# Attention values times scores: the eight matmuls of a chunk change their order between the two halves of PSUM

### What is the reference?

```python
q = (elu(q) + 1.0) / sqrt(E);  k = elu(k) + 1.0
memory = cumsum(einsum('blhe,blhf->blhef', k * lam**-t, v), axis=1)
k_sum  = cumsum(k * lam**-t, axis=1)
num = einsum('blhe,blhef->blhf', q * lam**t, memory)
den = einsum('blhe,blhe->blh',  q * lam**t, k_sum)[..., None] + 1e-5
out = num / den
```

### What was edited?

The two loops around line 855 are exchanged: the half `u` becomes the inner one and `j` the outer one. So the eight matmuls go lower, upper, lower, upper, and so on, instead of four lower and then four upper. Operands, output addresses, start flags, waits and the semaphore on the eighth matmul are the same, and nothing else in the program is touched.

```diff
@@ -848,10 +848,10 @@
                     need(eng, "p_done", b.count(NC, c + 1))
-                    for u in range(2):
-                        outs = po[u * HC:(u + 1) * HC, 0:H * E1].rearrange("p (g j e) -> p g j e", g=2, j=4)
-                        values = vm[:, b.par, u, c, :, :].rearrange("p g (j e) -> p g j e", j=4)
-                        for j in range(4):
+                    for j in range(4):
+                        for u in range(2):
+                            outs = po[u * HC:(u + 1) * HC, 0:H * E1].rearrange("p (g j e) -> p g j e", g=2, j=4)
+                            values = vm[:, b.par, u, c, :, :].rearrange("p g (j e) -> p g j e", j=4)
                             mm = eng.matmul(outs[:, :, j, :], P[:, c % 2, u, j, :], values[:, :, j, :],
                                             start=(c == 0 and u == 0 and j == 0), stop=(j == 3), skip_group_check=True)
                     mm.then_inc(S["o_ps"], 1)
```

### What did one profiled run look like?

How to read it: one execution, slowest core, us unless ns; L and a number is a source line. 1 busy time by engine, 2 the same in 40 slices (tenths; PEclk the granted TensorE clock), 3 DMA queues, 4 the chain that set the end, 5 groups by cost and what they waited for, 6 DMA issues and landing times.

```text
span 1022.7 us, 21522 instructions
## 1 busy us (share of the span) xinstructions
PE 776.5 (76%) x6361; PEld 649.9 (64%) x6361; DVE 641.7 (63%) x2137; ACT 517.8 (51%) x1034; POOL 367.5 (36%) x341
## 2 busy tenths in 40 slices
PE   4599999999999999999998300027877687767662
PEld 4488988889888888888886300015655565555551
DVE  3478888888799787987887488853333233323220
ACT  0656677667766676667765565623222222222220
POOL 7122111121112111211111100026777777787874
PEclk9799999999999999999999655558777777778887
DMA  3000111021101111111101100023444444444432
GB/s 106 1 25 17 44 60 52 25 59 43 59 16 58 43 58 35 40 58 43 58 16 36 55 1 0 0 68 65 76 77 84 68 73 78 83 71 81 74 57 23
DMA packets 70493, 50.78 MB, mean 50 GB/s; under 512 B 10240, under 2 KB 66816, under 8 KB 70432
## 3 DMA queue, kind: packets, MB, share of 16 engines
q1 hardware_dynamic: 50976, 36.38, 12.2%
q0 software_dynamic: 19456, 13.74, 9.7%
HBM read 29.86 MB, written 20.23 MB: 49 GB/s over the span
## 4 chain that ended last, share of the span: by engine, by line
PE 48%; issue 17%; DVE 10%; POOL 9%; DMA 8%; ACT 6%; DVEq 1%; POOLq 0%; SPq 0%; ACTq 0%
DMA f<-token_rows,idx 7%; PE ps L819 6%; PE po L933 5%; PE pa L767 5%; PE pa L792 4%; POOL out_dram L552 4%; PE po L855 4%; ACT qb L633 3%; POOL f L542 3%; PE pst L833 3%; PE pa L799 2%; PE pc L889 2%; PE po L846 2%; PE pa L925 1%; PE pa L917 1%
## 5 line engine op out<-in xcount | busy, mean ns | idle before, releaser
L552 POOL DMA_INDIRECT out_dram<-tqk,idx x96 | 154.3, 1607 | 48.1 <-issue 38.6
L542 POOL DMA_INDIRECT f<-token_rows,idx x96 | 96.5, 1006 | 85.6 <-issue 76.9
L933 PE MATMUL po<-qb 114*128 114x128 f32 (+1 forms) x576 | 111.8, 349 | 5.3 <-ACT qb L720 5.2
L767 PE MATMUL pa<-wc,xT 128*128 128x128 f32 x768 | 104.0, 280 | 6.9 <-DMA wc<-in_L_tok_kernel_dram 6.0
L819 PE MATMUL ps<-qb,kd 128*128 128x256 f32 x384 | 101.2, 386 | 3.3 <-ACT qb L633 2.4
L933 PEld LDWEIGHTS po<-qb 114*128 114x128 f32 (+1 forms) x576 | 97.4, 248 | 8.9 <-ACT qb L720 7.4
L767 PEld LDWEIGHTS pa<-wc,xT 128*128 128x128 f32 x768 | 97.0, 196 | 7.9 <-issue 7.1
L506 POOL TENSOR_TENSOR wnorm<-wnorm,expo 128x6 f32<-128x6 f32 x16 | 21.2, 1323 | 223.5 <-DVE wnorm L1026 210.5
L855 PE MATMUL po<-vm,P 128*64 128x34 f32 x1536 | 83.6, 224 | 0.0
L917 PE MATMUL pa<-ident,f 128*128 128x128 f32 (+2 forms) x96 | 21.9, 350 | 79.6 <-DMA f<-token_rows,idx 79.5
L855 PEld LDWEIGHTS po<-vm,P 128*64 128x64 f32 x1536 | 81.8, 137 | 0.0
(11 more groups left out here) (234 smaller groups left out, 1981.7 us busy)
## 6 DMA issues: line engine op xcount, KB each, us to landing
token_rows<-row SPq DMA_DIRECT2D x16, 480.0 KB, 3.1
xT<-in_x_cols_dram SPq DMA_DIRECT2D x17, 388.0 KB, 3.6
out_dram<-h SPq DMA_DIRECT2D x16, 384.0 KB, 2.6
kd<-in_L_ffn_W_up_dram SPq DMA_DIRECT2D x32, 170.5 KB
qb<-in_L_ffn_W_down_dram SPq DMA_DIRECT2D x32, 114.0 KB
xr<-in_x_rows_dram SPq DMA_DIRECT2D x17, 192.0 KB, 3.0
qb<-in_L_ffn_W_down_dram SPq DMA_DIRECT2D x32, 56.5 KB
f<-token_rows,idx POOLq DMA_INDIRECT x96, 2.7
```

Of the source, the lines that this page charges most:

```text
L542: eng.indirect_dma_start(out=xg[0:n, e.par, t, :], out_offset=None, in_=rows[:, :], in_offset=bass.IndirectOffsetOnAxis(ap=idx[0:n, e.k, t ...
L552: eng.indirect_dma_start(out=out_rows, out_offset=bass.IndirectOffsetOnAxis(ap=idx[0:n, e.k, t:t + 1], axis=0), in_=yw[0:n, e.par, t, :], ...
L767: eng.matmul(dst, xT[:, b.par, a:a + C], wc[:, t, :], start=(t == 0), stop=False)
L933: mm = eng.matmul(p_dn[0:n, t * D:(t + 1) * D], act[:, e.par, k, SLOT0[t]:SLOT0[t] + n], wdn[:, e.k, k, :], start=(k == 0), stop=(k == 2))
```

### How fast was the old version?

| | us |
|---|---|
| median of 3 runs | 1027.42 |
| lowest, highest | 1026.72, 1028.7 |
| the profiled execution | 1024.46 |
| its span in the trace | 1022.7 |
| attention stage, all three batches interleaved | about 60 to 560 |
| threshold search | about 565 to 690 |
| experts | about 690 to 1010 |

### What was predicted before the run?

PE's throughput was taken to bound the attention stage. Savings of 1.3 (chunk 2), 8.0 (chunks 3 and 4) and 2.3 (chunk 5), less 0.6, gave 11.0 us: 1027.4 to 1016.4 us, range 1011 to 1024.5.

### Faster or slower?

New time over old: 0.9906, so faster.

| | before | after |
|---|---|---|
| median of 4 runs, us | 1028.06 | 1018.40 |
| lowest, highest | 1026.72, 1029.58 | 1016.02, 1018.96 |
| profiled execution, us (span) | 1024.46 (1022.7) | 1018.69 (1017.0) |

The ratio is 0.9906, with a 95% interval from 0.9889 to 0.9923: the changed kernel is about 9.7 us faster (7.9 to 11.4).

What follows compares the result with a forecast made beforehand.

Steps and rivals of the forecast that it cites:

- One chunk: Line 855's sixteen weight loads in a chunk take 0.61 us instead of 0.86, 0.25 us less.
- Chunks 0 and 1 keep nothing: Behind chunk 1, PE waits at S 3 for ACT's `qb`; the saving becomes a longer wait: 0 us.
- Chunk 2 keeps 0.08 us: Behind chunk 2, PE's transposes need DVE's `hn`; 0.25 us shrinks to 0.08, 1.3 us in 16 batches.
- Chunks 3 and 4 keep all: Behind these chunks other engines leave room or follow PE, so each keeps 0.25 us: 8.0 us in 16 batches.
- Chunk 5 keeps it in passes without a turn: Kept where the loop does not turn, lost to the `tsum` wait after a turn: nine batches at 0.25, 2.3 us.
- The sum: Over the attention stage's chunks, 11.6 us less about 0.6 for the last two batches: 11.0 us saved.
- Passes: Passes of the attention loop become about 0.8 us shorter without a turn, about 0.6 with one.
- No effect: Rival, 8%: line 855's fast middle is something else, or another engine's chain takes the gain; time 1027 us.
- slower: Rival, 5%: each switch between line 855's column halves costs up to 0.09 us; time 1037 to 1062 us.
- A larger step with both halves at work: Part of a 14% rival: line 855's load step rises to some 0.04 us, 0.12 saved per chunk; time 1022 us.
- More being kept: Rival, 6%: DVE's and ACT's work behind S 3 starts earlier than thought; time 1007 to 1012 us.
- Experts and search keep their length: Outside the attention stage, the experts and search stages were to take as long as before.

Runs made afterwards that it cites:

- the run with chunks 0 to 2 alone: Kernel before, with the halves alternating in chunks 0, 1 and 2 of each batch only: ratio 0.9996 to the kernel before.
- the run with both bars gone and four and four: Kernel before, halves not alternating, two of four second-half `qb` copies made earlier and DVE making `hn` ahead of P of chunk 3: ratio 0.9973.
- two and two: Kernel before, with line 855's matmuls ordered two lower, two upper, two lower, two upper in all chunks: ratio 0.9925.
- early `qb`: Changed kernel, with two of the four copies of the second half of `qb` moved to where ACT is idle: ratio 0.9874 to the kernel before.
- chunks 3 to 5: Kernel before, with the halves alternating in chunks 3, 4 and 5 of each batch only: ratio 0.9922 to the kernel before.

### Why was the prediction right?

- **One chunk.** Forecast 0.61 us of loads instead of 0.86; measured 0.61. The step between two loads, 0.058 us in each half and half of that on average with both at work, was read from the trace of before and holds. That the step would be 0.03 throughout is not so: the loads come in pairs, 0.007 us apart, a pair every 0.058 us. The Trainium skill, "TensorE: Matmul & The Clock Gate", Part 3, has weight loads overlap matmuls in flight only across row groups; here the row groups are the same, sixteen loads of 0.138 us pass in 0.61 us instead of 0.86 through nothing but the order of the halves, so on this point the measurement decides against it. The Trainium skill's "TensorEngine Tiling (Array Packing)", Tiling Modes, says that different tiles can execute weight loads and matmuls in parallel. With that these traces agree.
- **Chunks 0 and 1 keep nothing.** Right, by the wait of 0.53 us and by the run with chunks 0 to 2 alone.
- **Chunk 2 keeps 0.08 us.** Too much: 31.72 against 31.69 us a pass is 0.03, and the run with chunks 0 to 2 alone has 0.04. The mis-sized term is the handover. I took 0.04 us, from `qb` to PE. From `hn` to PE's load it is 318.05 - 317.92 = 0.13 after, and 323.72 - 323.60 = 0.12 before. PE already started almost as early as it could, without waiting for `hn`, as the run with both bars gone and four and four shows. That is 0.8 us of the sum.
- **Chunks 3 and 4 keep all.** Right: 0.51 us a pass.
- **Chunk 5 keeps it in passes without a turn.** Right: 0.26 us there, and the floor of 13.85 us behind a turn shows that it is the turn that takes it elsewhere. The count of nine batches came out, but not as reckoned: of the six waits in the earlier trace rows five stand behind a turn, the sixth ahead of the first chunk, and the last batch has nothing behind its chunk 5.
- **The sum.** 11.0 forecast, 9.7 measured in the whole and 9.0 in the stage. With 0.03 for chunk 2 it would have been 10.2. The sum has no term for the clock, which it took to stay at 1.00 through the stage. In the trace of after it fell twice, for an estimated 2.7 us, and in the trace of before not at all. Without these the stage would have been shorter by about 11.7 us. So the nearness of 9.7 to 11.0 is in part luck: a loss that the sum did not have stands against a gain that is, without that loss, some 1.5 us above its corrected terms. Where these 1.5 us come from was not followed.
- **Passes.** 0.8 us shorter without a turn: 0.80. With one, about 0.6 forecast. The means of the five are 33.86 and 33.50 us, 0.37 apart; without the third of each, in which the clock fell after the change, 0.63. They vary by as much, so that is a weak check.
- **The rivals.** No effect and slower are out. A larger step with both halves at work did not come: the loads end when forecast. More being kept was possible only with the two bars away, as the later runs show.
- **Experts and search keep their length.** Within what they vary, 461.2 and 463.9 us behind the last chunk.

### What carries over to other kernels?

Matmuls that fill only half of the array's columns can work side by side with those of the other half, but only while both kinds stand close together in the program; interleave them one by one, and look in the trace whether loads come at one step or at half of it. Then ask behind each such place whom PE waits for next, and behind that one again: here a bar at `qb` hid a second at `hn`, taking away only the first gave 0.26 us of 0.48, and only both together let two more chunks bring their share. A group of instructions that occurs once in each pass measures a change of 0.03 us where whole times scatter by two.

### What did the runs show of the hardware?

- Two halves of the columns take loads of 64 columns independently: one each 0.058 us, both together two each 0.058 us, with 0.007 us between the two.
- A load of one half gets ahead of matmuls of the other that stand before it, as the earlier trace rows show, but by a few instructions only: against full alternation two and two cost 0.05 us in a chunk, four and four 0.25.
- Handovers to PE differ. From `qb` on ACT to PE's load it took 0.04 us, from `tsum` on DVE 277.31 - 277.26 = 0.05, but from `hn`, also on DVE, 0.13 in the changed kernel and 315.86 - 315.74 = 0.12 with early `qb`. The load behind `hn` waits for two semaphores and the one behind `tsum` for two as well, so their number does not explain it, and what does stays open.
- At the jump back of the loop DVE stands still for 2.6 to 3.0 us without a wait that the profile shows, and PE waits for `tsum` behind it, 7.1 us in five such passes of the trace after; without the jumps the kernel before is 0.9% faster.
- TensorE's granted clock fell from 2.4 to 1.2 GHz for 3.4 us in one pass of the loop in three traces (the changed kernel, chunks 3 to 5, and two and two), each time after PE had stood idle for 1.6 to 1.8 us at line 750. Such a pass took 34.7 to 35.0 us, where the others with a turn in these traces took 33.1 to 33.6. Idle times as long passed without a fall too, so the cause stays open.
